# Dummy matmuls at the head of a decoder block: released by one constant instead of five, and four instead of eight between the landing of x and the transposes

**Profile.** One profiled execution on the slowest core, in us unless ns is written; L12 is line 12 of the kernel. 1 busy time (PEld: TensorE's weight loads), 2 busy tenths in 40 slices (PEclk: granted clock), 3 DMA queues, 4 the chain that ended last, 5 costly groups with the idle time before them and its releaser, 6 DMA issues.

```text
span 106.9 us, 1786 instructions; the slowest of 8 cores (103.8 to 106.9 us)
## 1 busy us (share of the span) xinstructions
PE 98.9 (92%) x562; PEld 81.3 (76%) x562; DVE 80.5 (75%) x222; ACT 62.3 (58%) x112; POOL 54.9 (51%) x65
## 2 busy tenths in 40 slices
PE   2999999479999999999999999999999998999970
PEld 2998999479999988786878889879856635557860
DVE  0167943564999899997799959685968769999971
ACT  5066746085369924835679174999999620777200
POOL 5040000229959999972898796499000200169900
PEclk9999999967999999999999999999999999999999
DMA  2999999999998200000000000000000000000443
GB/s 90 182 205 372 187 143 190 292 298 389 319 274 322 86 3 0 0 0 0 9 0 0 0 0 3 0 3 6 0 0 0 0 0 0 0 0 0 104 162 132
DMA packets 3321, 10.08 MB, mean 94 GB/s; under 512 B 496, under 2 KB 752, under 8 KB 3056
## 3 DMA queue, kind: packets, MB, share of 16 engines
q1 hardware_dynamic: 3312, 9.97, 33.2%
HBM read 8.92 MB, written 1.05 MB: 93 GB/s over the span
## 4 chain that ended last, share of the span: by engine, by line
PE 64%; DMA 14%; DVE 9%; issue 3%; POOL 3%; SPq 3%; DVEq 0%; POOLq 0%
DMA x<-x_dram 14%; PE tree L905 7%; PE bank L816 4%; PE bank L795 4%; PE bank L824 4%; PE bank L794 3%; PE bank L818 3%; PE bank L793 3%; PE tree L867 3%; PE bank L896 3%; SPq L235 2%; POOL r L395 2%; PE tree L733 2%; DVE both_lo L1353 2%; PE tree L745 2%
## 5 line engine op out<-in xcount | busy, mean ns | idle before, releaser
L320 POOL TENSOR_TENSOR small<-small,minus_half 128x2 f32<-128x2 f32 x5 | 4.4, 872 | 15.6 <-DVE small L1100 14.6
L1094 DVE BATCH_NORM_STATS2 small<-x 128x6 f32<-128x512 f32 x8 | 5.3, 684 | 7.1 <-DMA x<-x_dram 7.0
L363 POOL TENSOR_TENSOR small<-small,minus_half 128x1 f32<-128x1 f32 x2 | 1.1, 556 | 15.2 <-DVE small L1334 15.2
L702 PE MATMUL tree<-avg 128*128 128x128 f32 x42 | 6.3, 323 | 2.1 <-POOL centre L302 2.1
L702 PEld LDWEIGHTS tree<-avg 128*128 128x128 f32 x42 | 6.1, 237 | 2.1 <-POOL centre L302 2.1
L905 PE MATMUL tree<-pt,gx 128*128 128x512 f32 x16 | 7.6, 598 | 0.0
L395 POOL TENSOR_TENSOR r<-x,lt 128x512 f32<-128x512 f32 x4 | 5.5, 1391 | 2.2 <-DVE lt L1162 2.2
L816 PE MATMUL bank<-wo_hi,both_hi 128*128 128x512 f32 x16 | 6.6, 411 | 0.0
L795 PE MATMUL bank<-both_lo,wr_hi 128*128 128x512 f32 x16 | 6.4, 399 | 0.0
L818 PE MATMUL bank<-wo_lo,both_hi 128*128 128x512 f32 x16 | 6.3, 395 | 0.0
L794 PE MATMUL bank<-both_hi,wr_lo 128*128 128x512 f32 x16 | 6.3, 394 | 0.0
(11 more groups left out here) (223 smaller groups left out, 342.0 us busy)
## 6 DMA issues: line engine op xcount, KB each, us to landing
x<-x_dram SPq DMA_DIRECT2D x2, 512.0 KB, 9.6
raw_a<-wf_dram SPq DMA_DIRECT2D x4, 256.0 KB, 7.6
raw_b<-wc_dram SPq DMA_DIRECT2D x2, 512.0 KB, 9.9
prob<-wr_dram SPq DMA_DIRECT2D x2, 512.0 KB, 17.1
ctx<-ctx_dram SPq DMA_DIRECT2D x2, 512.0 KB, 17.4
raw_a<-wo_dram SPq DMA_DIRECT2D x2, 512.0 KB, 15.3
raw_b<-wq_dram SPq DMA_DIRECT2D x1, 1024.0 KB, 17.5
lt<-lt_dram SPq DMA_DIRECT2D x1, 1024.0 KB, 20.9
```

Source lines behind the costliest of these rows:

```text
L702: pe.matmul(theta_bank(1)[:, 0:P], avg[:, :], avg[:, :], start=True, stop=True)
L1094: dve.bn_stats(B[b].raw[:, s, 0:6], B[b].x[:, s, :]).then_inc(done[b].raw, 1)
```

**Starting point.**

| what | value |
|---|---|
| median of the runs | 108.3 us |
| the profiled execution's own time | 108.79 us |
| its span, slowest core (6) | 106.9 us |
| spans of cores 0 to 7 | 104.8, 104.7, 104.6, 103.8, 104.4, 105.8, 106.9, 104.1 us |
| busy: PE, DVE, ACT, POOL | 98.9, 80.5, 62.3, 54.9 us |
| chain that ended last (core 6): PE, DMA, DVE | 64%, 14%, 9% of the span |
| core 6, 20 to 22 us: PE busy | 0.03 us |
| core 6, 22 to 24 us: granted TensorE clock | 0.51 |

**Task.**

```python
x = x + attn(layernorm(x), Wr, Wf, Wc, Wo, ln_scale)     # gated scan: f = sigmoid(xWf), c = silu(xWc), r = silu(xWr)
x = x + xattn(layernorm(x), ctx, theta, phi, g, ...)     # softmax attention over the columns, layer norm, relu, projection
x = x + ffn(layernorm(x))                                # ternary weights
# x and ctx: 16 x 256 x 512 in float32, Wr, Wf, Wc, Wo: 512 x 512
```

**Change tried.** The dummies wait for the first constant that is written, which is now `avg`, and the wait for all five stands ahead of the transposes. `ident` is cleared second. The dummies behind the landing of x, behind the statistics and behind the means become 2, 1 and 1 instead of 3, 2 and 3.

```diff
-WARM, WARM_ROWS, WARM_STATS, WARM_SPREAD = 13, 3, 2, 3
+WARM, WARM_ROWS, WARM_STATS, WARM_SPREAD = 13, 2, 1, 1
...
             def constants():
+                pool.memset(avg[:, :], 1.0 / P).then_inc(const_done, 1)
                 pool.memset(ident[:, :], 0.0).then_inc(const_done, 1)
-                pool.memset(avg[:, :], 1.0 / P).then_inc(const_done, 1)
                 pool.memset(minus_half[:, :], -0.5).then_inc(const_done, 1)
-                pool.wait_ge(const_done, 1)
+                pool.wait_ge(const_done, 2)
...
-            pe.wait_ge(const_done, 5)
+            pe.wait_ge(const_done, 1)
...
             def transpose_first(s):
 
+                pe.wait_ge(const_done, 5)
                 pe.wait_ge(done[0].norm if s else first_norm, 1)
```

**Estimate beforehand.** The prediction took the slowest core, whose chain runs through the second x landing at 18.96 us, to set the time. Zero gain there, but 0.3 us taken for other runs, gave 108.0 us, range 107.2 to 109.0.

**After the run.** New time over old: 1.0127, so slower.

The changed kernel takes 110.11 us (median of six runs, 109.05 to 110.45) against 108.36 us for the kernel before, measured again beside it (108.14 to 108.84). The ratio is 1.0127 with a 95% interval of 1.0093 to 1.0160: slower by 1.3%, clear of its interval but under 2%. The profiled execution took 109.05 us, with a span of 107.2 us on core 7.

A forecast was written before the change was run, and what follows sets the result against it.

The forecast's parts named there:

- the queue of dummies: TensorE's dummy products ahead of the first transposes: starting about 1.0 us sooner, four fewer, they end 2.0 to 2.4 us sooner.
- The release: At the first transposes: once the dummies end sooner, the norm instead of the dummies lets the transposes start, on all cores.
- 0.25 to 1.5 us at the transposes: Gain at the first transposes from dummies no longer in front: 0.25 us on core 6, up to 1.5 us on core 0.
- the slowest core waits for the second x: The slowest core's chain runs through the second x landing at 18.96 us whatever TensorE does, so its gain is zero.
- the 0.3 us gained: Gain taken for the whole kernel, as other runs need not have core 6 so late; gives 108.0 us.
- Its way to the slower side: Fewer dummies leave TensorE idle before the transposes, so 1.2 GHz falls on first gate products: 109.2 us; chance of slower 0.23.
- its 1 us: Loss on the first gate products from 2 us at half pace, about 1 us.
- the early dummies delay x: At the first x, raised in the experiments: early dummies make it land late, after 6.3 us; no chance given.

**Why the prediction was wrong: the queue it removed cost nothing on the core that sets the time, and the idle time it left costs the clock.**

The change let the dummy products of TensorE start about 1 us sooner and took four of 21 away. The main cause of the loss, shown: TensorE then runs out of dummy work ahead of the first transposes on the cores whose first x lands late, the granted clock falls from 2.4 to 1.2 GHz there, and the first transposes and products run at half pace. Of the cores in the five runs compared, 20 of 40 had a mean clock under 0.986, with a median span of 106.9 us against 104.4 us for the others, and the slowest core of each run was one of them. In the runs of the kernel before on two chips it was 2 of 304 cores. With the early start kept, the dummies behind x restored and four added at the head, it was 0 of 80, and the kernel took 108.31 us against 108.64 us (ratio 0.9985, 0.9949 to 1.0021), so the loss was gone.

Not all of the 2.5 us between those medians is the clock: the cores hit are nearly all those with a late x (in two traces of the changed kernel all eight with x at 7.15 us or later and one of the other eight), and in a trace of the kernel before, at a clock of 1.00, the two cores with the latest x (8.30 and 8.37 us) took 106.4 and 106.7 us where the other six took 103.4 to 105.5 us.

The Trainium skill, page "TensorE: Matmul & The Clock Gate", section "What's actually happening" in Part 1, says that the throttled state is the default and that activity releases it, and lists two states, 1.2 and 2.4 GHz; the traces of the cores hit agree, in stretches at 0.50 and at 1.00 and mixtures between them. Its section "HAM oscillation — how this bites in real kernels" describes a wait for a DMA that sends the engine back to the lower level so that the next products start slow. A trace of the changed kernel agrees here too: after 2.40 us of waiting for x, four passes took 1.22 us and eight transposes 1.94 us, where they take 0.71 and 1.06 us at the upper level.

Point by point:

- The prediction said that the queue of dummies would end 2.0 to 2.4 us sooner and that the normalised x would then release the transposes. The release was right: they start 0.15 us after their operand, 10.63 against 10.48 us on the slowest core. The end of the queue was not, where x is late, as the last dummies wait for x and its statistics whenever the first ones start: they ended at 11.27 us with the change and at 11.37 us without, on two cores with x at 8.43 and 8.37 us.
- It said that this gains 0.25 to 1.5 us at the transposes. That holds only where x comes early: with x at 4.61 us the transposes of the kernel before stood 1.36 us behind their operand, and with x at 4.91 us those of the changed kernel 0.14 us. It rested on one trace in which x landed at 4.58 to 5.51 us. In a second trace of the same kernel x landed between 4.61 and 8.37 us by core, and on its slowest core the transposes started at 11.23 us, right behind an operand that was ready at 11.18 us: no queue, nothing to gain.
- It said that the slowest core waits for the second x, so that its gain is zero, and took 0.3 us for runs in which that core is not so late. This is the step that failed. In the second trace of the kernel before and in both of the changed kernel, the chain of the slowest core opens with the first x, which lands late there (at 8.37, 7.68 and 8.43 us). Its gain is zero as well, and it is exactly there that the removed dummies had filled the idle time. In place of the 0.3 us gained stands a loss of 1.75 us in the medians, 1.4 us by the ratio.
- Its way to the slower side had the right mechanism, idle time and then the lower clock on the first products, but stood outside the sum, with a time of 109.2 us (108.3 us and its 1 us make 109.3 us) and a chance of 0.23. The 1 us was for 2 us at half pace. Two cores with x at nearly the same time (8.43 us with the change, 8.37 us without) show 1.24 us more from the first transposes to those of batch 1, and 1.3 us more at the end, but with the clock low for about 7 us, part of which fell into waiting. On the slowest core of the first trace of the changed kernel it was low for about 3.4 us, and that stretch took 23.09 - 10.63 = 12.46 us, against 11.60 us on the core without loss of clock: 0.86 us. So the size was near by luck, as a longer stretch of low clock cost about what it gave for a shorter one. What it missed is that half of the cores are hit, and that in every run one of them is the slowest.

Which part does the harm: the early start with all 21 dummies kept took 109.38 us against 108.17 us (ratio 1.0116, 1.0047 to 1.0186), with 7 of 32 cores hit. The first 13 dummies wait for nothing but the constant, so when they start a microsecond sooner they also end about that much sooner, and a gap of up to 2.0 us opens before a late x. The smaller counts with the late start took 108.70 us against the same 108.17 us (1.0044, 1.0014 to 1.0074), with 6 of 80 cores hit. Both together give 1.27%, no more than the early start alone within the intervals. How the loss divides between the gap before the landing and those behind it stays open: the change with four more dummies at the head gave four times from 108.10 to 110.24 us, with 2 of its 32 cores hit.

That the early dummies delay x was a rival, and it fell: x also landed as late as 8.37 us in the kernel before, and with the early start and a full queue the time was that of before. Nor was the loss chance: run again, the changed kernel took 109.74 us against 108.64 us for the kernel before (ratio 1.0162, 1.0052 to 1.0273), with 7 of 16 cores hit. A late x is a draw of each execution, and what the change took away is what covered it.

**What to carry to other kernels.**

Here the dummy products were not a queue to be shortened to the typical arrival; they bridged to the latest arrival among all cores, and that core set the metric. When their release moves forward, add at the front what moved and keep those behind the arrival: with both the loss was gone, and that the longer front alone is enough was not shown. Before a term rests on when a transfer lands, look at more than one execution: the latest landing of one trace was 3 us ahead of the next one's.

**What the runs showed of the hardware.**

- The landing of a load issued at the same time (0.74 us after the start) varied from 4.58 to 8.43 us by core and execution, and in one execution of the unchanged kernel from 4.61 to 8.37 us.
- Gaps well under the 2 us of the kernel before were enough for the clock to fall: 0.80, 0.89 and 0.55 us, broken by four passes each, on core 7 of the changed kernel. On core 3 of its second trace 0.26, 0.89 and 0.55 us were enough, while a core of the first with 0.61, 0.89 and 0.55 us kept the clock. With gaps of 1.32 and 0.67 us but six and ten passes behind them it stayed up, and with the early start alone even with 2.03 and 0.67 us. The other way round, on a core with the early start alone it fell after gaps of 1.50 and 0.67 us with the same six and ten passes, so the gaps alone do not decide.
- The recorded clock is 1.00 at the head although the first passes run slowly: 26 passes of the head took 5.90 us on core 7 (227 ns each), while ten later ones took 1.38 us (138 ns each, the end of the last one included), and ten at a recorded clock of about 0.5 took 2.50 us (250 ns each). By their pace the first passes ran near the lower level, which the recorded clock does not show.
